# Attention of a four-block kernel: features in rows, parts and maxima placed by transfers, scores two pairs ahead

## The chip, the cores and the metric

The kernel runs on one core of a Trainium2 chip. The metric is the device time of one execution in microseconds (us). TensorE (PE) multiplies, VectorE (DVE), ScalarE (ACT) and GpSimd (POOL) work on SBUF and PSUM, and SyncE (SP) issues most transfers; each engine runs its own list of instructions in order, and they meet at semaphores.

## The reference

Input x is 4 batches of 512 tokens with 128 features. Four residual blocks follow each other; the change is in the first.

```python
x = x + attention(layernorm(x))      # 16 heads of 8 features, rope, causal mask
x = x + moe_ffn(layernorm(x))        # 8 experts, top 2, and a shared one, hidden 512
x = x + scan_block(layernorm(x))     # conv, gated linear recurrence
x = x + moe_ffn(layernorm(x))        # the same weights

q, k = rope(q), rope(k)              # t * cos + rot(t) * sin, per feature
scores = einsum('bhqd,bhkd->bhqk', q, k) / 8 + mask
out = softmax(scores) @ v            # then @ Wo.T + bo
```

## The kernel before

Attention works on 32 pairs of heads n, eight for each batch a. A head's queries and keys are float32 values split into bf16 parts, high, middle and low, six slots of 8 features each; a product over 48 rows is then as exact as wanted. A pair's two heads lie in the two halves of the partitions (rows 0 to 63 and 64 to 127 of the arrays `q1T` and `kT`, which the profile names `heads_arena`).

For a batch, PE first makes queries and keys with a token in each partition (L1228, `pre_queries_keys`). POOL (`rope`; for the first half of the first batch VectorE, `rope_first`) turns and splits them into `q_tok` and `k_tok`. PE transposes these (L1241, `pre_T`) in four steps a batch, half of the pairs of one of the two at a time, and ScalarE (keys, L944) and VectorE (queries, L1844) copy the results to `kT` and `q1T`.

For a pair, scores are made twice. First with a query in each row (`scores`, L1267, units S0, S1, S2): VectorE takes each row's maximum out of them (`row_max`, L1853) and `split_max` (L1863) writes it as two bf16 values beside the query's parts. The queries with the maximum are transposed again (`queries_with_max`, L1241) and copied to `q2T` by ScalarE (L901). Then transposed, with a key in each row (`scores_T`, L1292, units T0, T1, T2; 50 rows, since two carry the maximum against -1): ScalarE's exponentials read them (L908), and `weigh_values` (L1317) multiplies the result with values and ones into a PSUM bank kept for it. After every second pair ScalarE copies that bank (`take_weighed`, L913), PE folds and turns it (`weighed_T`, L1331, after five filler products at L1327 into an unused half), and VectorE divides (L1872, L1873). L1272 and L1297 add the mask.

PSUM units go round a ring of three slots (`RING = 3`) in the order that `ring_order` writes out. `give` makes PE wait until the unit three earlier has been read; `take` is the reader's side. A pair's order on PE is S0 and S1 of pair n+1, queries of n, value products of n-1, T0 of n, S2 of n+1, T1 of n, `weighed_T` for even n from 2 on, T2 of n, and then steps of the next batch. Each other engine has its own loop over the pairs, with other work between: VectorE splits expert weights (`take_low_weights`, L1908), POOL adds the bias and does rope.

SP issues the loads at the start: constants, the feed-forward block's weights (4.84 MB, L577, `ffn_in`), batches 2 and 3 and the scan's inputs; then it fills the row tables of the expert stage with 32 transfers (L588, 16 of 1 MB), stores the split weights and loads what comes later. POOL's scatter waits for all fills.

Of the kernel before, what the change touches and what calls it, by code (L numbers as in the profile page):

```python
# [22 lines left out]
MAX_AT = 6 * HD  # L23
# [22 lines left out]
STATS_IN = {0: 7, 1: 12}  # L46
TOPS_TO = [0, 2, 5, 8, 11, 14, 15] + [16] * (PAIRS - 6)
# [13 lines left out]
ROPE_STEPS = 5  # L61
# [12 lines left out]
def ring_order():  # L74

    order = [("xn", 0), ("qk", 0), ("v", 0), ("kT", 0, 0), ("qT", 0, 0)]
    order += [("S", 0, u) for u in range(3)]
    for n in range(PAIRS):
        a, p = divmod(n, HP)
        after = n + 1 < PAIRS  # L80
        if after:
            order += [("S", n + 1, 0), ("S", n + 1, 1)]
        order += [("T", n, 0)]
        if after:
            order += [("S", n + 1, 2)]
        order += [("T", n, 1)]
        if n >= 2 and n % 2 == 0:
            order += [("w", n // 2 - 1)]
        order += [("T", n, 2)]
# [4 lines left out]
        if n == 2:  # L94
            order += [("kT", 0, 1), ("qT", 0, 1)]
        if a + 1 < B:
            order += {0: [("xn", a + 1)], 1: [("qk", a + 1), ("v", a + 1)],
                      5: [("kT", a + 1, 0), ("qT", a + 1, 0)], 6: [("kT", a + 1, 1), ("qT", a + 1, 1)]}.get(p, [])
    return order + [("w", QUADS - 1), ("at", B - 1), ("wo", B - 1)]
# [145 lines left out]
def hybrid_block_kernel(nc, x_in, wqkv_in, wo_in, bo_in, w1_in, b1_in, w2_in, b2_in, wg_in, gate_rows_in,  # L245
# [3 lines left out]
    with ExitStack() as ctx:  # L249
# [8 lines left out]
        wqkv = sb("wqkv", [P, 3 * D])  # L258
# [13 lines left out]
        cos = sb("cos", [P, TT, 2, HD])  # L272
        sin = sb("sin", [P, TT, 2, HD])
# [36 lines left out]
        q_tok = sb("q_tok", [P, 2, TT, H, W2], BF16)  # L310
        k_tok = sb("k_tok", [P, TT, H, W2], BF16)
# [8 lines left out]
        q2T = sb("q2T", [P, 2, L], BF16)  # L320
# [41 lines left out]
        def part(t, at, shape, dt=F32):  # L362
# [17 lines left out]
        max_words = q_tok[:].bitcast(F32)[:, :, :, :, MAX_AT // 2]  # L380
        q_words_flat = q_tok[:].rearrange("p a t h w -> p (a t h w)").bitcast(F32)
# [18 lines left out]
        routeT4 = q_words_flat[0:X, 0:B * L].rearrange("p (a l) -> p a l", a=B)  # L400
        bias_tmp = heads_arena[:, 2048:2048 + 2 * P]
        q_words = q_tok[:].rearrange("p a t h w -> p (a t h w)").bitcast(F32)
# [4 lines left out]
        k_words = k_tok[:].rearrange("p t h w -> p (t h w)").bitcast(F32)  # L407
# [43 lines left out]
        roped = sem("roped")  # L451
        warm_ready = sem("warm_ready")
        rope_step = sem("rope_step")
        half_read = sem("half_read")
        split_done = sem("split_done")
        q2T_made = sem("q2T_made")
        q2T_ready = sem("q2T_ready")
# [56 lines left out]
        attn_loads = [(wqkv, wqkv_in), (cos, cos_in), (sin, sin_in), (fold, fold_in), (neg_eye, neg_eye_in), (mask_qk, mask_qk_in),  # L514
# [4 lines left out]
                      ]  # L519

# [49 lines left out]
        def _(sp):  # L570
            sp.dma_start(x_all[:, 0], x_dram[0]).then_inc(x_loaded[0], 16)
            sp.dma_start(ident[:], ident_dram).then_inc(ident_in, 16)
            for dst, src in attn_loads:
                sp.dma_start(whole(dst), src).then_inc(consts_in, 16)
            sp.dma_start(x_all[:, 1], x_dram[1]).then_inc(x_loaded[1], 16)
# [7 lines left out]
            for r in range(FFNS):  # L583
                for i in range(FILLS):
                    start = i * B * L if i < E else E * B * L + (i - E) * P
                    end = start + (B * L if i < E else P)
                    fill = grids[:, FILL_AT + 2 * i:FILL_AT + 2 * i + ROW // 2].bitcast(I32)
                    sp.dma_start(rows_dram[r].ap()[start:end, :].rearrange("(n p) d -> p n d", p=P),  # L588
                                 fill.unsqueeze(1).broadcast_to([P, (end - start) // P, ROW // 2])).then_inc(zeroed, 16)
            of_parts = weights_dram.ap().rearrange("(x p) (w f) -> p w x f", p=P, w=2)  # L590
# [3 lines left out]
            sp.wait_ge(roped, B)  # L594
# [62 lines left out]
            tiles(0)  # L657
            tiles(1)
# [7 lines left out]
        def _(pool):  # L666
# [8 lines left out]
            nc.gpsimd.memset(k_tok[:, :, :, MAX_AT:MAX_AT + 2], -1.0).then_inc(pads_set, 1)  # L675
            inverse_root(0)
            nc.gpsimd.memset(bias_rows[:].bitcast(I32), 0)
            nc.gpsimd.memset(ones[:], 1.0)
            pool.wait_ge(xna_ready, TT)
            nc.gpsimd.memset(v_flat[:], 0.0).then_inc(pads_set, 1)  # L680
            pool.wait_ge(pads_set, 4)
            nc.gpsimd.memset(v_tok[:, :, :, :, HD:HD + 1], 1.0)
            nc.gpsimd.memset(v_tok[:, :, :, :, 2 * VW + HD:2 * VW + HD + 1], 1.0).then_inc(pads_set, 1)
            nc.gpsimd.memset(q_tok[:, 1].bitcast(I32), 0)
# [18 lines left out]
            def by_head(t):  # L703
                return t.rearrange("p t (k h d) -> p t k h d", k=2, h=H)

            def rope(a, heads):

                qt = q_tok[:, a % 2]
                pool.wait_ge(slot_free[slot_of(("qk", a))], filled(("qk", a)))
                if a == 1:  # L710
                    pool.wait_ge(roped, 1)
                even, odd = slice(0, HD, 2), slice(1, HD, 2)
                many = heads.stop - heads.start
                for t in range(TT):
                    qk, c_to, s_to = (of[:, t, :].rearrange("p (k h d) -> p k h d", k=2, h=H)[:, :, heads] for of in (qk_sb, rope_c, rope_s))

                    def all_heads(table, part):
                        x = table[:, t, :, part]
                        return x.unsqueeze(2).broadcast_to([P, 2, many, x.shape[2]])

                    nc.gpsimd.tensor_tensor(c_to, qk, all_heads(cos, slice(0, HD)), ALU.mult)
                    for to, of in ((even, odd), (odd, even)):
                        ins = nc.gpsimd.tensor_tensor(s_to[:, :, :, to], qk[:, :, :, of], all_heads(sin, to), ALU.mult)
                if a == 0:
                    ins.then_inc(half_read, 1)
                    pool.wait_ge(half_read, 1)
                else:
                    link(ins)
                c_all, s_all = (of.rearrange("p t (k w) -> p (t k) w", k=2)[:, :, heads.start * HD:heads.stop * HD] for of in (rope_c, rope_s))
                link(nc.gpsimd.tensor_tensor(c_all, c_all, s_all, ALU.add))  # L730
                q32, k32 = (rope_c[:, :, k * D:(k + 1) * D].rearrange("p t (h d) -> p t h d", h=H)[:, :, heads] for k in range(2))
                qr, kr = (rope_s[:, :, k * D:(k + 1) * D].rearrange("p t (h d) -> p t h d", h=H)[:, :, heads] for k in range(2))

                def q_slot(n):
                    return qt[:, :, heads, n * HD:(n + 1) * HD]

                def k_slot(n):
                    return k_tok[:, :, heads, n * HD:(n + 1) * HD]

                if a == 1:  # L740
                    pool.wait_ge(slot_full[slot_of(("kT", 0, 1))], filled(("kT", 0, 1)))
                nc.gpsimd.tensor_copy(q_slot(0), q32)
                link(nc.gpsimd.tensor_copy(k_slot(0), k32))
                nc.gpsimd.tensor_tensor(qr, q32, q_slot(0), ALU.subtract)
                link(nc.gpsimd.tensor_tensor(kr, k32, k_slot(0), ALU.subtract))
                nc.gpsimd.tensor_copy(q_slot(1), qr)
                link(nc.gpsimd.tensor_copy(k_slot(1), kr))
                nc.gpsimd.tensor_copy(q_slot(2), q_slot(0))
                nc.gpsimd.tensor_copy(k_slot(3), k_slot(0))
                nc.gpsimd.tensor_copy(q_slot(4), q_slot(0))  # L750
                nc.gpsimd.tensor_copy(k_slot(5), k_slot(0))
                nc.gpsimd.tensor_copy(q_slot(3), q_slot(1))
                nc.gpsimd.tensor_copy(k_slot(2), k_slot(1))
                nc.gpsimd.tensor_tensor(q_slot(5), qr, q_slot(1), ALU.subtract)
                nc.gpsimd.tensor_tensor(k_slot(4), kr, k_slot(1), ALU.subtract).then_inc(roped, 1)
# [138 lines left out]
        def _(act):  # L894
# [69 lines left out]
            for n in range(PAIRS):  # L964
# [9 lines left out]
                if n == 2:  # L974
                    pre_keys(0, 1)
# [1403 lines left out]
```

## Time and profile before

| what | us |
|---|---|
| median of three runs | 597.05 |
| lowest and highest | 594.91, 601.01 |
| the profiled execution, its own time | 596.32 |
| its span | 594.3 |
| attention, about | 21 to 240 of the span |
| PE, DVE, ACT, POOL busy in the span | 506.6, 448.6, 351.7, 300.0 |

The profile is of one execution. Times in its rows count from the start of the span; a row gives start, duration, engine, source line, operation, output and input with shapes, and the number of instructions run together, and in brackets the idle time before it with what ended it.

### The profile page before, as it was taken

The numbers are of one execution on the slowest core, as the hardware profiler recorded it, in microseconds if no ns is written. First come the engines' busy times: TensorE is split into PE (matmuls) and PEld (weight loads), VectorE is DVE, ScalarE is ACT, GpSimd is POOL, SyncE is SP. The second block draws the span as 40 slices with busy tenths as digits, with TensorE's granted clock in tenths as the row PEclk, the third lists the DMA queues.
The fourth block names the chain that finished last, engine by engine and source line by source line (L and its number), as shares of the span: only waits on it lengthen the run. The fifth ranks groups of instructions, "written<-read, shape, count | busy, mean of one in ns | idle before, by whom it ended". The sixth has DMA issues, their size and how long they took to land.

```text
span 594.3 us, 14864 instructions
## 1 busy us (share of the span) xinstructions
PE 506.6 (85%) x5375; PEld 343.4 (58%) x5375; DVE 448.6 (75%) x1198; ACT 351.7 (59%) x498; POOL 300.0 (50%) x332
## 2 busy tenths in 40 slices
PE   7697889878989998767999999689999997999940
PEld 3355656555656565633568888324445553888840
DVE  5878775867596877877739988299899774799846
ACT  2355666657767766345728888144567680788830
POOL 7659003910580001878725677465354673368760
PEclk9889999989999999779989999987899897999985
DMA  7999999800041000011247975310000114686716
GB/s 236 310 201 200 205 206 200 129 1 1 2 162 47 2 2 2 1 36 43 67 127 224 280 226 165 108 61 0 2 28 11 35 42 120 201 257 209 251 49 203
DMA packets 77388, 69.13 MB, mean 116 GB/s; under 512 B 7725, under 2 KB 64678, under 8 KB 77062
## 3 DMA queue, kind: packets, MB, share of 16 engines
q1 hardware_dynamic: 69318, 56.20, 39.3%
q0 software_dynamic: 4544, 9.38, 4.4%
q10 hardware_dynamic: 3456, 2.62, 1.4%
q8 instruction: 44, 0.72, 0.5%
q14 instruction: 26, 0.21, 0.1%
HBM read 37.29 MB, written 30.88 MB: 115 GB/s over the span
## 4 chain that ended last, share of the span: by engine, by line
PE 30%; DVE 8%; POOL 4%; issue 3%; DMA 3%; ACT 2%; SPq 1%; POOLq 0%; DVEq 0%; ACTq 0%
PE ps L1559 8%; PE ps L1573 6%; PE ps L1574 3%; PE ps L1553 3%; POOL rows_dram L842 3%; PE ps L1429 2%; DMA arena<-y_dram 2%; PE ps L1547 1%; PE ps L1507 1%; DVE x_all L2149 1%; DVE x_all L2145 1%; PE ps L1645 1%; PE ps L1635 1%; DMA y_dram<-arena,goes_to 1%; DVE stats L1781 1%
## 5 line engine op out<-in xcount | busy, mean ns | idle before, releaser
L851 POOL DMA_INDIRECT y_dram<-arena,goes_to x78 | 92.8, 1190 | 63.1 <-DVE goes_to L2108 33.9
L908 ACT ACTIVATE probs<-ps 128x768 f32<-128x768 f32 (+1 forms) x96 | 82.7, 884 | 55.8 <-PE ps L1297 55.6
L1853 DVE TENSOR_REDUCE q_tok<-ps 128x2 f32<-128x256 f32 (+3 forms) x128 | 98.3, 818 | 21.5 <-PE ps L1272 21.1
L669 POOL TENSOR_TENSOR rstd<-var_eps,minus_half 128x4 f32<-128x4 f32 x16 | 18.1, 1130 | 127.9 <-DVE var_eps L1789 127.8
L842 POOL DMA_INDIRECT rows_dram<-probs,idx x64 | 68.2, 1065 | 24.7 <-issue 17.4
L1092 ACT ACTIVATE arena<-ps,up_back 128x512 f32<-128x512 f32 x78 | 53.5, 686 | 32.3 <-PE ps L1559 32.1
L1559 PE MATMUL ps<-arena 128*128 128x128 f16 x936 | 64.9, 219 | 0.1
L2120 DVE SCALAR_TENSOR_TENSOR probs<-arena,hid_scale,probs 128x512 f16<-128x512 f32 x78 | 58.6, 752 | 8.3 <-ACT probs L1097 4.2
L1559 PEld LDWEIGHTS ps<-arena 128*128 128x128 f16 x936 | 58.7, 97 | 10.1 <-issue 0.8
L1573 PE MATMUL ps<-w,probs 128*128 x312 | 59.9, 273 | 3.2 <-DVE probs L2120 3.1
L1097 ACT ACTIVATE probs<-arena,hid_scale 128x512 f16<-128x512 f32 x78 | 56.3, 722 | 2.6
L1574 PE MATMUL ps<-w,probs 128*128 x312 | 55.7, 219 | 0.0
L1429 PE MATMUL ps<-w,ident_f 128*128 128x512 f16 x144 | 42.6, 421 | 8.0 <-issue 3.7
L1267 PE MATMUL ps<-heads_arena 48*128 48x128 bf16 (+3 forms) x256 | 36.7, 305 | 13.4 <-DVE q_tok L1853 7.6
L1292 PE MATMUL ps<-q2T,heads_arena 50*128 50x512 bf16 (+3 forms) x256 | 37.9, 307 | 7.9 <-DVE q_tok L1853 3.5
L1317 PE MATMUL ps<-probs,v_tok 128*32 128x256 f32 (+3 forms) x512 | 41.9, 445 | 2.5 <-ACT probs L908 2.5
L2128 DVE TENSOR_REDUCE arena<-ps 128x128 f32<-128x256 f32 x78 | 33.1, 425 | 9.0 <-PE ps L1574 2.7
L1573 PEld LDWEIGHTS ps<-w,probs 128*128 128x128 f16 x312 | 30.5, 98 | 7.5 <-issue 4.8
L1272 PE MATMUL ps<-mask_qk,neg_eye 64*128 64x128 bf16 x512 | 34.4, 218 | 0.0
L1297 PE MATMUL ps<-mask_kq,neg_eye 64*128 64x128 bf16 x512 | 32.3, 218 | 0.0
L1048 ACT ACTIVATE arena<-ps,b,up_back 128x512 f32<-128x512 f32 x32 | 23.1, 772 | 15.5 <-PE ps L1487 7.8
L1429 PEld LDWEIGHTS ps<-w,ident_f 128*128 128x128 f16 x144 | 14.0, 105 | 29.9 <-issue 12.3
(265 smaller groups left out, 1142.3 us busy)
## 6 DMA issues: line engine op xcount, KB each, us to landing
arena<-weights_dram SPq DMA_DIRECT2D x78, 256.0 KB
rows_dram<-grids SPq DMA_DIRECT2D x16, 1040.0 KB, 17.1
qk_sb<-rows_dram SPq DMA_DIRECT2D x78, 65.0 KB
arena<-in_w SPq DMA_DIRECT2D x2, 2304.0 KB
weights_dram<-w SPq DMA_DIRECT2D x2, 1152.0 KB, 7.3
arena<-y_dram SPq DMA_DIRECT2D x16, 128.0 KB, 5.3
arena<-y_dram ACTq DMA_DIRECT2D x16, 128.0 KB, 5.4
y_dram<-arena,goes_to POOLq DMA_INDIRECT x78
```

Of the source, the lines that this page charges most:

```text
L842: nc.gpsimd.indirect_dma_start(rows_dram[r].ap(), bass.IndirectOffsetOnAxis(ap=idx[:, r, b, t, k:k + 1], axis=0), xrow_words_of(r, b)[:, t ...
L851: nc.gpsimd.indirect_dma_start(y_dram.ap(), bass.IndirectOffsetOnAxis(ap=goes_to[:, n % AT_GO:n % AT_GO + 1], axis=0), y_t[:, n % YT, :], ...
L908: nc.scalar.activation(probs[:, n % 2, :, PROB_AT[u]:PROB_AT[u] + size], ps[:, of:of + 2, 0:size], ACT.Exp).then_inc(slot_free[slot_of(("T ...
L1092: nc.scalar.activation(hid_t[:, n % HT, :], ps[:, of, :], ACT.Gelu, scale=up_back[:]).then_inc(bank_free[of], 1)
L1097: nc.scalar.activation(hid16_t[:, n % HT, 0, :], hid_t[:, n % HT, :], ACT.Identity, scale=hid_scale[:]).then_inc(high_t_ready, 1)
L1317: mm = pe.matmul(ps[group:group + OW, PV_BANK, j * P:L], v_flat[:, at_v:at_v + OW], probs[:, n % 2, h, at[j]:at[j] + L - P * j], start=(p ...
L1429: pe.matmul(ps[:, to, :], ident_f16[:], w1[:, 0, 0, :], start=True, stop=True, skip_group_check=True)
L1559: mm = pe.matmul(ps[:, to, c * P:(c + 1) * P], w1t[:, s % WT, w, c * P:(c + 1) * P], xgT[:, n % GT, v, :], start=False, stop=(v == 1), ski ...
L1573: pe.matmul(halves, hid16_t[:, n % HT, 0, c * P:(c + 1) * P], parts, start=(c == 0), stop=False, skip_group_check=True)
L1574: mm = pe.matmul(halves[:, 0, :], hid16_t[:, n % HT, 1, c * P:(c + 1) * P], parts[:, 0, :], start=False, stop=(c == C - 1), skip_group_che ...
L1853: ins = nc.vector.tensor_reduce(max_words[:, a % 2, t, 2 * p:2 * p + 2], ps[:, of:of + 2, o:o + keys], AX.X, ALU.max)
L2120: nc.vector.scalar_tensor_tensor(hid16_t[:, n % HT, 1, :], hid_t[:, n % HT, :], hid_scale[:], hid16_t[:, n % HT, 0, :], ALU.mult, ALU.subt ...
```

## The change

Weights for queries and keys are put in feature order beside a copy with neighbours exchanged (`wqkv` 5D wide), so that products come out with features in rows and rope needs no shuffle. The split parts are copied to their places in `q1T` and `kT` by 12 transfers a batch (128 KB each), in place of transposes and copies. VectorE's maxima are turned by one small transposition (`turn_max`), copied (`copy_max`), and placed by two transfers (`place_max`) into rows 62 and 63 of each half of `q1T`, which now serves both kinds of scores; `q2T` goes. Scores are made two pairs ahead. The value products stand between T1 and T2, and the turn of the weighed values behind T2, without fillers. Feed-forward loads are issued by ScalarE; fills become 80 transfers of 512 rows (260 KB) or 128, two a pair (one where parts are placed), the last 26 after the first expert tiles. The weights' store and late loads stand behind SP's loop. Layer norm and weight steps move two pairs back.

```diff
-ROPE_STEPS = 5
+XN_IN = {0: 1, 2: 2, 10: 3}
+Q_IN = {0: 1, 3: 2, 11: 3}
+K_IN = {1: 1, 4: 2, 12: 3}
+V_IN = {1: 1, 9: 2, 17: 3}
+SLOTS_IN = {4: (1, 0, 6), 5: (1, 6, 12), **{8 * b - 6 + i: (b, 3 * i, 3 * i + 3) for b in (2, 3) for i in range(4)}}
+FILL_ROWS = 4
+EARLY_FILLS = 2 * PAIRS - len(SLOTS_IN)
...
         def _(sp):
...
-            for dst, src in ffn_loads:
-                sp.dma_start(whole(dst), src).then_inc(ffn_in, 16)
+            def place(b, part, k, slot):
+                sp.dma_start((q1T, kT)[k][slot::HD, b % 2], parts[:, part, k, :]).then_inc(placed, 16)
...
+            def place_max(n):
+                a, p = divmod(n, HP)
+                sp.wait_ge(max_copied, n + 1)
+                for w in range(2):
+                    sp.dma_start(q1T[MAX_AT + w::W2, a % 2, p, :].rearrange("h (t k) -> h t k", t=TT),
+                                 max_rows[w::2, n % 2, :]).then_inc(max_placed[n % 2], 16)
...
             sp.wait_ge(ffn_in, 16 * len(ffn_loads))
+            filled_to = 0
+            for n in range(PAIRS):
+                place_max(n)
+                if n in SLOTS_IN:
+                    place_some(*SLOTS_IN[n])
+                for r, i, start, rows in fills[filled_to:filled_to + (1 if n in SLOTS_IN else 2)]:
+                    fill(r, i, start, rows)
+                filled_to += 1 if n in SLOTS_IN else 2
             sp.wait_ge(low_ready, PIECES)
             for w in range(2):
                 sp.dma_start(of_parts[:, w], w1[:, w]).then_inc(weights_stored, 16)
...
             tiles(0)
+            for r, i, start, rows in fills[EARLY_FILLS:]:
+                fill(r, i, start, rows)
             tiles(1)
...
-            nc.gpsimd.memset(q_tok[:, 0].bitcast(I32), 0)
-            nc.gpsimd.memset(k_tok[:].bitcast(I32), 0).then_inc(pads_set, 1)
+            nc.gpsimd.memset(v_flat[:], 0.0).then_inc(pads_set, 1)
+            nc.gpsimd.memset(kT[:, 0].rearrange("p a l -> p (a l)"), -1.0).then_inc(heads_set, 1)
             pool.wait_ge(pads_set, 2)
             inverse_root(0)
...
             pre_tokens(0)
+            first_parts()
+            for dst, src in ffn_loads:
+                nc.scalar.dma_start(whole(dst), src).then_inc(ffn_in, 16)
...
-                queries_with_max(n)
                 exps(n, 0)
...
+            def pre_rows(a, name):
+                to = give((name, a))
+                read_by(("xn", a))
+                at = 2 * D * ("q", "k").index(name)
+                for i in range(2):
+                    mm = pe.matmul(ps[:, to + i, :], wqkv[:, at + i * D:at + (i + 1) * D], xnT[:], start=True, stop=True)
+                mm.then_inc(slot_full[slot_of((name, a))], 1)
...
             def scores_T(n, u):
                 a, p = divmod(n, HP)
                 to = give(("T", n, u))
                 if u == 0:
-                    pe.wait_ge(q2T_ready, n + 1)
+                    pe.wait_ge(max_placed[n % 2], 32 * (n // 2 + 1))
...
             def weighed_T(g):
                 to = give(("w", g))
-                if g < QUADS - 1:
-                    for _ in range(5):
-                        pe.matmul(ps[:, to + 1, 0:2 * P], ident16[:], mask_qk[:].rearrange("p a b -> p (a b)"), start=True, stop=True,
-                                  skip_group_check=True)
                 pe.wait_ge(weighed_ready, g + 1)
...
+            for n in range(2):
+                for u in range(3):
+                    scores(n, u)
+            turn_max(0)
             for n in range(PAIRS):
                 a, p = divmod(n, HP)
-                after = n + 1 < PAIRS
-                if after:
-                    scores(n + 1, 0)
-                    scores(n + 1, 1)
-                queries_with_max(n)
+                ahead = n + 2 < PAIRS
+                if ahead:
+                    scores(n + 2, 0)
+                    scores(n + 2, 1)
+                if n + 1 < PAIRS:
+                    turn_max(n + 1)
+                scores_T(n, 0)
+                if ahead:
+                    scores(n + 2, 2)
+                scores_T(n, 1)
                 if n >= 1:
                     weigh_values(n - 1)
-                scores_T(n, 0)
-                if after:
-                    scores(n + 1, 2)
-                scores_T(n, 1)
+                scores_T(n, 2)
                 if n >= 2 and n % 2 == 0:
                     weighed_T(n // 2 - 1)
-                scores_T(n, 2)
...
             for n in range(PAIRS):
                 a, p = divmod(n, HP)
+                ahead = n + 2 < PAIRS
+                if ahead:
+                    row_max(n + 2, 0)
                 if n + 1 < PAIRS:
-                    for u in range(3):
-                        row_max(n + 1, u)
-                    split_max(n + 1)
+                    copy_max(n + 1)
+                if ahead:
+                    row_max(n + 2, 1)
+                    row_max(n + 2, 2)
+                    split_max(n + 2)
                 if n >= 2 and n % 2 == 0:
                     divide(n // 2 - 1)
...
-                if 12 <= n < 28:
-                    take_low_weights((n - 12) // PIECES, (n - 12) % PIECES)
+                if 14 <= n < 30:
+                    take_low_weights((n - 14) // PIECES, (n - 14) % PIECES)
```

## Rows read from the trace of the kernel before

**Rows 1.** Table of windows: from, to, length, PE, PEld, DVE, ACT, POOL busy, clock.
```profile
21.00:240.00 219.00, 187.57 (x2692) 128.25 (x2692) 164.92 (x314) 137.60 (x181) 81.13 (x118) 0.97 0.56 102
24.00:30.00 6.00, 3.53 (x35) 2.15 (x35) 4.57 (x9) 3.13 (x4) 5.64 (x12) 0.55 1.15 234
```

**Rows 2.** Timeline of PE: first and last T0.
```profile
26.39 0.61 PE L1292 MATMUL ps<-q2T,heads_arena 50*128 50x512 bf16 x2 [0.77 <-ACT q2T L901]
...
235.73 0.39 PE L1292 MATMUL ps<-q2T,heads_arena 50*128 50x512 bf16 x2
```

**Rows 3.** Timeline of PE, two late pairs.
```profile
217.09 0.23 PE L1267 MATMUL ps<-heads_arena 48*128 48x128 bf16 x2
...
218.19 1.28 PE L1317 MATMUL ps<-probs,v_tok 128*32 128x512 f32 x16
219.41 0.39 PE L1292 MATMUL ps<-q2T,heads_arena 50*128 50x512 bf16 x2
...
220.08 0.33 PE L1292 MATMUL ps<-q2T,heads_arena 50*128 50x384 bf16 x2
...
221.59 1.02 PE L1331 MATMUL ps<-fold,weighed 128*128 128x64 f32 x8
222.54 0.28 PE L1292 MATMUL ps<-q2T,heads_arena 50*128 50x256 bf16 x2
...
222.95 0.22 PE L1267 MATMUL ps<-heads_arena 48*128 48x128 bf16 x2
...
227.49 0.23 PE L1267 MATMUL ps<-heads_arena 48*128 48x128 bf16 x2
```

**Rows 4.** Timeline of DVE, the same stretch.
```profile
217.25 0.81 DVE L1908 SCALAR_TENSOR_TENSOR w<-arena,down_scale,w 128x576 f16<-128x576 f32 x1
217.98 1.88 DVE L1853 TENSOR_REDUCE q_tok<-ps 128x2 f32<-128x256 f32 x3
220.28 1.23 DVE L1853 TENSOR_REDUCE q_tok<-ps 128x2 f32<-128x1024 f32 x1 [0.42 <-PE ps L1272]
221.64 0.20 DVE L1863 TENSOR_TENSOR q_tok<-q_tok 128x8 bf16<-128x8 f32 x1
...
228.10 1.89 DVE L1853 TENSOR_REDUCE q_tok<-ps 128x2 f32<-128x256 f32 x3 [0.34 <-PE ps L1272]
```

**Rows 5.** Timeline of ACT, the same stretch.
```profile
219.95 1.02 ACT L908 ACTIVATE probs<-ps 128x1024 f32<-128x1024 f32 x1 [1.07 <-PE ps L1297]
220.87 0.58 ACT L913 COPY weighed<-ps 128x512 f32<-128x512 f32 x1
```

**Rows 6.** Timeline of the start, several engines.
```profile
2.50 1.80 POOL L673 MEMSET k_tok<- 128x2048 int32 x1
...
6.52 0.50 SPq L577 DMA_DIRECT2D wg<-in_wg  x1
...
7.93 2.30 POOL L680 MEMSET v_tok<- 128x2640 f32 x1 [0.95 <-DVE xn L1795]
...
9.02 1.97 PE L1228 MATMUL ps<-wqkv,xnT 128*128 128x256 f32 x8 [0.77 <-ACT xnT L917]
...
20.97 0.23 PE L1267 MATMUL ps<-heads_arena 48*128 48x128 bf16 x2 [1.52 <-DVE heads_arena L1844]
...
23.10 53.76 SPq L588 DMA_DIRECT2D rows_dram<-grids  x19
```

**Rows 7.** Timeline of PE, transposes of a half-batch of keys.
```profile
46.14 1.07 PE L1241 MATMUL ps<-ident,k_tok 128*128 128x128 bf16 x16
```

**Rows 8.** Waits from 21 to 240 us: waiting for, us in total, times, longest.
```profile
PE ps L1267 <- ACT heads_arena L944: 2.8, 5, 0.6
```

**Rows 9.** Timeline of DVE, a 512-wide operation.
```profile
212.68 0.69 DVE L1880 TENSOR_TENSOR x_all<-ps,x_all 128x512 f32<-128x512 f32 x1 [1.00 <-PE ps L1345]
```

**Rows 10.** DMA issues: a small load, with the us from issue to landing.
```profile
neg_eye<-in_neg_eye SPq DMA_DIRECT2D x1, 64.0 KB, 2.1
```

**Rows 11.** Timeline of DVE near the end of attention.
```profile
233.56 0.86 DVE L1781 BATCH_NORM_STATS2 stats<-x_all 128x6 f32<-128x128 f32 x4
```

More of the change, by code:

```diff
@@ L22 @@
 W2 = 64
-MAX_AT = 6 * HD
+MAX_AT = W2 - 2
 E = 8
@@ L93, in ring_order @@
             order += [("wo", a - 1)]
[L94 to L98, printed above, removed]
+        for name, steps in (("xn", XN_IN), ("q", Q_IN), ("k", K_IN), ("v", V_IN)):
+            if n in steps:
+                order += [(name, steps[n])]
     return order + [("w", QUADS - 1), ("at", B - 1), ("wo", B - 1)]
@@ L519, in hybrid_block_kernel @@
                       ]
+        fills = []
+        for r in range(FFNS):
+            fills += [(r, i, i * B * L + j * FILL_ROWS * P, FILL_ROWS * P) for i in range(E) for j in range(B * L // (FILL_ROWS * P))]
+            fills += [(r, i, E * B * L + (i - E) * P, P) for i in range(E, FILLS)]
         def xf_of(r, b):
@@ L581, in _, with fill, place_some @@
                 sp.dma_start(whole(dst), src).then_inc(scan_in, 16)
-            sp.wait_ge(ffn_in, 16 * len(ffn_loads))
[L583 to L590, printed above, removed]
+            def place_max(n):
[4 more added lines that the diff above has]
+                                 max_rows[w::2, n % 2, :]).then_inc(max_placed[n % 2], 16)
+            def fill(r, i, start, rows):
+                of = grids[:, FILL_AT + 2 * i:FILL_AT + 2 * i + ROW // 2].bitcast(I32)
+                sp.dma_start(rows_dram[r].ap()[start:start + rows, :].rearrange("(n p) d -> p n d", p=P),
+                             of.unsqueeze(1).broadcast_to([P, rows // P, ROW // 2])).then_inc(zeroed, 16)
+            def place_some(b, start, end):
+                sp.wait_ge(heads_set, 4)
+                for part, k, slot in PLACINGS[start:end]:
+                    sp.wait_ge(parts_ready, PARTS * (b - 1) + part + 1)
+                    place(b, part, k, slot)
+            of_parts = weights_dram.ap().rearrange("(x p) (w f) -> p w x f", p=P, w=2)
+            sp.wait_ge(ffn_in, 16 * len(ffn_loads))
+            filled_to = 0
[6 more added lines that the diff above has]
+                filled_to += 1 if n in SLOTS_IN else 2
+            assert filled_to == EARLY_FILLS
             sp.wait_ge(low_ready, PIECES)
@@ L701, in link @@
                 pool.wait_ge(pool_step, steps[0])
[L703 to L755, printed above, removed]
@@ new lines, in rope_first @@
+                ready = (q_parts, first_k_parts)
+                for k, name in enumerate(("q", "k")):
+                    of = take((name, 0))
+                    scale = (1.0 / HD, 1.0)[k]
+                    nc.vector.scalar_tensor_tensor(x[:, k], ps[:, of, :], scale, cos, ALU.mult, ALU.mult)
+                    nc.vector.scalar_tensor_tensor(rest[:, k], ps[:, of + 1, :], scale, sin, ALU.mult, ALU.mult
+                                                   ).then_inc(slot_free[slot_of((name, 0))], 1)
+                    dve.wait_ge(slot_free[slot_of((name, 0))], filled((name, 0)))
+                    nc.vector.tensor_tensor(x[:, k], x[:, k], rest[:, k], ALU.add).then_inc(first_step, 1)
@@ L1848, in row_max @@
+                for k in range(2):
+                    dve.wait_ge(ready[k], 1)
+                    nc.vector.tensor_tensor(rest[:, k], x[:, k], parts[:, 0, k, :], ALU.subtract).then_inc(first_step, 1)
+                for k in range(2):
+                    dve.wait_ge(ready[k], 2)
+                    nc.vector.tensor_tensor(parts[:, 2, k, :], rest[:, k], parts[:, 1, k, :], ALU.subtract).then_inc(ready[k], 1)
             def row_max(n, u):
@@ L2334, in shape_constants, with row_orders @@
     }
+def row_orders():
+    rows = np.arange(D).reshape(HP, 2, HD).transpose(1, 2, 0)
+    swapped = rows[:, np.arange(HD) ^ 1]
+    return rows.ravel(), swapped.ravel()
 def kernel(**inputs):
```

393 lines of the change are left out of this document (185 added, 208 removed).

## The prediction

> **What bounds the kernel now.** I read the table of windows first. From 21 to 240 us, the attention, TensorE is busy 187.6 of 219 us, VectorE 165 and ScalarE 138 [rows 1]: no engine is full, so the order of waits sets the time. The first transposed score product starts at 26.39 and the last at 235.73 [rows 2]. These 31 intervals take 209.3 us, and the rest of the kernel, some 360 us, is almost untouched. Next I laid the timelines of two late pairs side by side, TensorE [rows 3], VectorE [rows 4], ScalarE [rows 5]. The first scores start at 217.09, 222.95 and 227.49: an even pair, which carries a turn of the weighed values, takes 5.86 us and an odd one 4.54, together 10.4. The reader sees a chain on TensorE: scores, queries with their maxima, 1.28 us of value products, transposed scores; then it waits for an exponential (1.02) or for the copy of the weighed values (0.58). VectorE's maxima lie beside it, since their scores were issued before the value products. 15.5 times 10.4 is 161.2 us; the other 48 us of the 209.3 are the preparation of batches and what it disturbs.
>
> **The change: the pair loop.** Units share three slots in ring order, and a unit waits until the one three earlier has been read. In the new order, S0, S1, T0, S2, T1, T2, unit T1 waits for the maxima of S1, and the value products now stand behind T1. The scores of the next pair stand behind T2. So the maxima no longer run beside the value products, although the scores are two pairs ahead. The new chain of an odd pair: S0 start to its first maximum 0.6 (227.49 to 228.10); maxima of S0 and S1 1.88 and the new copy of the turned maxima between them about 0.2 (the 128x8 split takes 0.20; as a copy out of PSUM it could take a little more), so 2.1 [rows 4]; to T1 0.1 (bounds 0 and the 0.2 between 219.86, where the maxima end, and 220.08); T1 0.3; value products 1.2 from their start to that of the next product; T2 0.4 (222.54 to 222.95) [rows 3]. Sum 4.7, where it was 4.5. In an even pair the ring makes S0 wait for T1 and S1 for T2, but S0 stands behind the turn on TensorE: 0.6 + 2.1 + 0.1 + 0.3, then products to the end and the ScalarE copy with a step either side 2.0, turn to next product 0.95, sum about 6.0, where it was 5.9. T2 hides behind the copy. The third maximum (1.23) ends before the next S0, so it costs nothing. The removed query transposes, ScalarE's copy of them and the filler products ran beside these waits, and are worth nothing here.
>
> Over the loop: 15 odd at 4.7, 14 even at 6.0, n=0 at 4.7 and n=30, which has no scores ahead, about 3.8: 163.0 us. VectorE's divide ends an even pair late, and the weights step behind it (0.73, 217.25 to 217.98 [rows 4]) then stands before the maxima: 8 of these, 5.8 us. Preparation: features arrive in rows, so for seven half-batches two groups of 16 transposes (1.07 each [rows 7]) and a wait of some 0.8 (TensorE's waits for ScalarE's copies of them alone: 2.8 us in 5 [rows 8], and VectorE's copies as well) go: 7 x 2.9 = 20. Query and key products are two groups, each as long as the one before (1.97 [rows 6]), so three batches add 5.9. 48 - 20 + 6 = 34. After the long wait at the start (below) TensorE comes back at the lower level: granted clock 0.55 from 24 to 30 us [rows 1], 1.2 rather than 2.4 GHz; I put 2 us on it. Loop: 163.0 + 5.8 + 34 + 2 = 204.8, against 209.3: **-4.5 us**.
>
> **The start.** SP now waits for all feed-forward loads before its loop, and the loop's first job is to place the maxima of pair 0, which T0 of pair 0 waits for. Queued behind SP's wait are therefore all placements of maxima, those of later batches, and the fills. The loads themselves have moved from SP to ScalarE's queue, behind the first split parts. When does that queue reach them? The two POOL fills ahead of the first root grow: before 2 x 1.80; after 2.30 and a bf16 fill of 4096 elements, at the 0.88 ns per element of the 2048-element row 3.6 (if the rate goes by bytes, 1.8) [rows 6]: the root, hence the products, comes about 1.05 us later (bounds -0.8 and +1.05), at 10.1. Queries end at 12.0, keys at 14.0; the wider weights and tables, first on SP's queue, are there by then. VectorE then takes three 512-wide operations of 0.69 [rows 9] for the keys (to 16.2, after those of the queries), four to split (to 19.0), ScalarE's 512-wide casts (0.58 [rows 5]) between them. The last placement on ScalarE is issued by 19.5. Before, the loads were issued from 6.52 and had all landed by 23.10, when the fills behind that wait begin [rows 6]: 16.6 us. So the gate opens near 36.1; two placements of maxima at 0.5 an issue (the first load's row) and 2.1 to land (the 64 KB load's time [rows 10]) give T0 at 39.2: **+12.8 us**. Without the gate: placements landed 21.6, then the 5.4 us from first scores to T0 of before (20.97 to 26.39), less transposes and copy 1.2, plus one maximum, copy and placement 3.9, so 29.7, +3.3. That is the lower end.
>
> In the loop placements of maxima cost nothing as I read it: they are wanted about 5.6 us after the first scores of a pair; copied at 2.7, they have some 3 us, and about 1.2 more that T0 can slip before it moves T1, against 1.0 + 2.1 us of issue and landing. If they land late, every us beyond that is paid 31 times. What stands ahead of them on the queue is two fills of 260 KB a pair, where before 1 MB fills ran unhindered.
>
> The 64 KB row is the only price the trace has for a small transfer; its pieces are 512 bytes, and those of the maxima 256, which no row shows. The Trainium skill ("DMA: Bandwidth & Descriptors", Specifications) says that pieces under 512 bytes make the DMA read, modify and write. By that the landing would be longer; an estimate of twice 2.1 would take up the slack and pass it by a few tenths, some 5 us over 31 pairs. The sum stays with the row.
>
> **The end.** The last divide and the layer norms of the next stage began 2.2 us before the last transposed products (233.56 against 235.73 [rows 2, 11]). The turn of quad 14 now follows T2 and the divide follows it, so VectorE begins these norms about 1.0 us after T0 of the last pair: **+3.2** (bounds 0, if something else is late, and 3.2). The weights' store and late loads wait for the end of SP's loop; VectorE's long normalisation covers them, at most 1 us beyond it. Removing the rest of the fills from the start to after the first expert tiles costs nothing: the engines of the DMA are nearly idle there in the page's slices.
>
> Net: +12.8 - 4.5 + 3.2 = +11.5. The profiled execution took 596.3 (a span of 594.3 and 2.0 around it), 0.7 below the median of 597.05; with the sum made against it I forecast **608 us**. Its own range is 597 to 614: the gate's lower end takes 9.5 off, and 6 above is the weights' stores, the maxima a little late, or the slower of the small bounds together.
>
> **Rivals.** First, *look-ahead pays in full*: scores two pairs ahead, if VectorE frees its slots in time, leave TensorE only its own work. Summed from [rows 3], an odd pair is then about 3.5 and an even one 4.85, 8.35 against 10.4: 15.5 x 2.05 = 31.8 less, with preparation 14 less, and start and end still +16.0, 2 for the lower clock and the weights steps hidden: 596.3 - 31.8 - 14 + 16.0 + 2 = 568.5. For it: 31 us of idle TensorE in [rows 1]. Against: the ring has three slots whatever the distance, and T1 stands before the value products. Second, *the gate does not bind*: the loads land early, or run faster without other traffic; then the start is +3.3 and the time 596.3 + 3.3 - 4.5 + 3.2 = 598, no change. Third, slower: *the clock falls in the loop*. TensorE would wait some 1.2 us of each 4.7, and the filler products that stood in the waits are gone. If the granted clock drops, the value products and scores of each pair double; even at half of the pairs that is 16 x 1.5 = 24 us, giving 632; it decides from about one pair in three. Late maxima give the same time. For it: 0.55 from 24 to 30 us, where TensorE is busy 3.5 of 6 us; against: 0.97 over the whole stage with TensorE at 86% [rows 1].
>
> **How the numbers follow.** Forecast 0.55, look-ahead 0.20, gate open 0.14, clock or late maxima 0.11. The three runs of before spread from 594.9 to 601.0, so 1% is about what can be told. Faster by over 1% is look-ahead and a little of the gate case with a shorter loop: 0.24. Within 1% (591 to 603) is most of the open gate and the lower third of the forecast: 0.25. Slower: 0.51. The range takes the forecast with its bounds (597 to 614), the open gate, and reaches halfway to the outer cases: 577 to 622.
>
> **What would show it.** First transposed product near 39, with its TensorE wait ending at a placement of SP, and SP waiting for loads until 36. Late pairs 4.7 and 6.0 apart, with T1 released by VectorE's maxima and the value products directly behind. No transposes of queries and keys. The granted clock stays near 0.97. The prediction is wrong if pairs come under 4.3 on average (the ring does not bind), if T0 starts before 33, or if T0 itself waits for placements in most pairs.

## The result: 3.7% slower, and the profile after

The changed kernel takes 620.7 us (median of ten runs, 617.4 to 624.0) against 598.5 (ten runs, 594.9 to 601.5): a ratio of 1.0374, 95% interval 1.0334 to 1.0413. The forecast was slower, 608, 11 us above the median that it started from (597); the measured step is 22 us. The sign was right, the size was half.

The rows read as in the part before the prediction: S0 to S2 are the scores with queries in rows, T0 to T2 the transposed ones, a turn is `weighed_T`, the gate is SP's wait for the feed-forward loads. The two profiled executions can be laid over each other at three points: T0 of the first pair, T0 of the last, the end. The timeline of TensorE after:

```profile
44.53 0.61 PE L1300 MATMUL ps<-heads_arena 64*128 64x512 bf16 x2 [9.74 <-DMA heads_arena<-max_rows]
...
258.19 0.39 PE L1300 MATMUL ps<-heads_arena 64*128 64x512 bf16 x2
```

Against [rows 2], the first is 18.1 us late (44.53 - 26.39; forecast 12.8) and the last 22.5. The 31 intervals between take 213.7 us instead of 209.3, so +4.3 where -4.5 was forecast. The norms of the next stage begin 0.9 us after the last T0 (259.07), as forecast 1.0, where they began 2.2 ahead of it [rows 11]: +3.1. VectorE's row:

```profile
259.07 0.86 DVE L1786 BATCH_NORM_STATS2 stats<-x_all 128x6 f32<-128x128 f32 x4
```

From that last T0 to the end it is 366.3 us after and 358.6 before; in the profiles of the experiments below the same part takes 360.3 to 365.8, with 362 in the middle, so some 4 us of the profiled execution, which at 626.3 lies above all ten timed runs, are probably not of the change. The two profiles are 30 us apart and the medians 22, so a part read from one pair of profiles is good to a few us only.

Where the start goes, from the timeline, SP's and ScalarE's queues:

```profile
17.11 5.82 SPq L597 DMA_DIRECT2D heads_arena<-q_words  x9
...
20.42 2.14 ACTq L934 DMA_DIRECT2D heads_arena<-q_words  x3
22.59 0.79 ACTq L989 DMA_DIRECT2D wg<-in_wg  x1
...
26.33 0.43 SPq L611 DMA_DIRECT2D conv<-in_conv  x1
...
42.15 1.24 SPq L617 DMA_DIRECT2D heads_arena<-max_rows  x2
```

SP is done with its loads at 26.8 and waits until 42.15 for the feed-forward weights; only then do the first maxima go out, though they were copied at 32. That is the gate, 6.0 us later than the forecast 36.1: the loads are issued from 22.6 instead of 19.5, and they take 19.6 us to land instead of the 16.6 read from before.

Two late pairs on TensorE, to be held against [rows 3]:

```profile
193.00 0.22 PE L1273 MATMUL ps<-heads_arena 62*128 62x128 bf16 x2
...
194.08 0.39 PE L1300 MATMUL ps<-heads_arena 64*128 64x512 bf16 x2
...
195.67 0.34 PE L1300 MATMUL ps<-heads_arena 64*128 64x384 bf16 x2 [0.48 <-DVE max_words L1827]
...
196.05 1.28 PE L1325 MATMUL ps<-probs,v_tok 128*32 128x512 f32 x16
...
198.14 1.08 PE L1335 MATMUL ps<-fold,weighed 128*128 128x64 f32 x8 [0.32 <-ACT weighed L946]
199.15 0.23 PE L1273 MATMUL ps<-heads_arena 62*128 62x128 bf16 x2
...
200.08 0.39 PE L1300 MATMUL ps<-heads_arena 64*128 64x512 bf16 x2
...
201.56 0.39 PE L1273 MATMUL ps<-heads_arena 62*128 62x512 bf16 x2 [0.97 <-DVE max_words L1827]
...
205.61 0.39 PE L1300 MATMUL ps<-heads_arena 64*128 64x512 bf16 x2
```

and VectorE in between:

```profile
199.76 0.81 DVE L1886 SCALAR_TENSOR_TENSOR w<-arena,up_scale,w 128x576 f16<-128x576 f32 x1
200.48 1.02 DVE L1827 TENSOR_REDUCE max_words<-ps 128x2 f32<-128x256 f32 x2
201.41 0.20 DVE L1842 COPY max_rows<-ps 16x128 bf16<-16x128 bf16 x1
201.55 2.07 DVE L1827 TENSOR_REDUCE max_words<-ps 128x2 f32<-128x768 f32 x2
```

This is the chain of the forecast. T1 (195.67) waits for VectorE's maxima, the value products come right behind it, and the next scores behind T2 and the turn. From T0 to T0 it is 6.00 us with a turn (194.08 to 200.08) and 5.53 without (200.08 to 205.61), where a weight step (199.76) stands before the maxima. In e6 below, which takes the step away there, it is 4.81, and 4.67 from first scores to first scores (207.75 to 212.42), as the forecast counts it:

```profile
207.75 0.23 PE L1273 MATMUL ps<-heads_arena 62*128 62x128 bf16 x2
...
208.68 0.39 PE L1300 MATMUL ps<-heads_arena 64*128 64x512 bf16 x2
...
212.42 0.22 PE L1273 MATMUL ps<-heads_arena 62*128 62x128 bf16 x2
...
213.49 0.39 PE L1300 MATMUL ps<-heads_arena 64*128 64x512 bf16 x2
```

That is the forecast 4.7.

The loop is long in its first half. Of the 31 intervals the third is the longest, from 62.41 to 75.48: 13.1 us. TensorE, VectorE and POOL there:

```profile
66.62 1.08 PE L1335 MATMUL ps<-fold,weighed 128*128 128x64 f32 x8 [0.31 <-ACT weighed L946]
69.16 0.30 PE L1245 MATMUL ps<-ident,xn 128*128 128x128 f32 x1 [1.47 <-DVE xn L1800]
70.17 0.33 PE L1245 MATMUL ps<-ident,xn 128*128 128x128 f32 x1 [0.71 <-DVE xn L1800]
72.37 0.47 PE L1245 MATMUL ps<-ident,xn 128*128 128x128 f32 x1 [1.87 <-DVE xn L1800]
73.47 0.47 PE L1245 MATMUL ps<-ident,xn 128*128 128x128 f32 x1 [0.62 <-DVE xn L1800]
```
```profile
68.23 5.18 DVE L1800 TENSOR_SCALAR xn<-x_all,mean,rstd 128x128 f32<-128x128 f32 x4
```
```profile
66.58 2.35 POOL L762 TENSOR_TENSOR rope_c<-rope_c,rope_s 128x1024 f32<-128x1024 f32 x1
68.99 1.04 POOL L764 CAST q_words<-rope_c 128x1024 bf16<-128x1024 f32 x1
70.11 2.12 POOL L766 TENSOR_TENSOR rope_s<-rope_c,q_words 128x1024 f32<-128x1024 f32 x1
72.29 1.04 POOL L767 CAST q_words<-rope_s 128x1024 bf16<-128x1024 f32 x1
```

The normalisation of batch 2, four small operations, takes 5.18 us; alone they take 1.11 (in e5 and e10 below). Each part reaches TensorE 0.14 to 0.23 us after the end of one of POOL's operations (68.93, 70.03, 72.23, 73.33). VectorE is held while POOL works, and all seven of rope's operations are now 1024 wide (1.04 to 2.36 us). In the kernel before one of a batch's was 1024 wide and the others 128 to 512 (0.6 to 1.2 us). There the normalisation of batch 1 also stood beside rope, among copies of 256 elements (0.40 us each), and took 1.49:

```profile
29.34 1.49 DVE L1795 TENSOR_SCALAR xn<-x_all,mean,rstd 128x128 f32<-128x128 f32 x4
```

### The profile page after: what moved, and what is told of

The parts are those of the page before. It is cut to its first block and busy times, and to the rows that moved or that the text cites. A ratio compares the mean times of both kernels' runs of the same rounds, so it can differ in the third digit from the quotient of the medians.

```text
span 624.5 us, 14184 instructions
## 1 busy us (share of the span) xinstructions
PE 508.3 (81%) x4965; PEld 324.9 (52%) x4965; DVE 446.8 (72%) x1206; ACT 326.0 (52%) x465; POOL 269.1 (43%) x244
## 5 line engine op out<-in xcount | busy, mean ns | idle before, releaser
L1827 DVE TENSOR_REDUCE max_words<-ps 128x2 f32<-128x256 f32 (+3 forms) x128 | 98.9, 811 | 41.3 <-PE ps L1278 41.0
L861 POOL DMA_INDIRECT rows_dram<-probs,idx x64 | 66.2, 1035 | 26.2 <-issue 18.3
L1300 PE MATMUL ps<-heads_arena 64*128 64x512 bf16 (+3 forms) x256 | 39.6, 318 | 24.2 <-DVE max_words L1827 13.4
L1273 PE MATMUL ps<-heads_arena 62*128 62x128 bf16 (+3 forms) x256 | 38.6, 319 | 21.7 <-DVE max_words L1827 17.9
L1325 PE MATMUL ps<-probs,v_tok 128*32 128x256 f32 (+3 forms) x512 | 45.4, 476 | 1.0 <-ACT probs L941 0.9
L1278 PE MATMUL ps<-mask_qk,neg_eye 64*128 64x128 bf16 x512 | 36.1, 226 | 0.0
L1579 PEld LDWEIGHTS ps<-w,probs 128*128 128x128 f16 x312 | 30.5, 98 | 7.5 <-issue 4.7
L1305 PE MATMUL ps<-mask_kq,neg_eye 64*128 64x128 bf16 x512 | 33.9, 226 | 0.0
L1300 PEld LDWEIGHTS ps<-heads_arena 64*128 64x128 bf16 x256 | 12.7, 96 | 39.8 <-DVE max_words L1827 18.5
```

Of the source, the lines that this page charges most:

```text
L861: nc.gpsimd.indirect_dma_start(rows_dram[r].ap(), bass.IndirectOffsetOnAxis(ap=idx[:, r, b, t, k:k + 1], axis=0), xrow_words_of(r, b)[:, t ...
L1300: pe.matmul(ps[:, to + h, o:o + size], kT[rows, a % 2, p, j * P:(j + 1) * P], q1T[rows, a % 2, p, j * P:L], start=True, stop=False)
L1579: pe.matmul(halves, hid16_t[:, n % HT, 0, c * P:(c + 1) * P], parts, start=(c == 0), stop=False, skip_group_check=True)
L1827: ins = nc.vector.tensor_reduce(max_words[:, n % 2, :, t], ps[:, of:of + 2, o:o + keys], AX.X, ALU.max)
```

## The experiments

Ratios are to the kernel before, run again beside each experiment; the changed kernel is at 1.0374. Differences in us are of medians. Edits are to the changed kernel.

**e1: the gate.** Take the wait off the first maxima.

```diff
-            sp.wait_ge(ffn_in, 16 * len(ffn_loads))
...
             for n in range(PAIRS):
                 place_max(n)
+                if n == 2:
+                    sp.wait_ge(ffn_in, 16 * len(ffn_loads))
```

(The fills of pairs 0 and 1 follow at pairs 2 and 3.)

> The wait for the feed-forward loads and the first fills move behind the placement of the maxima of pairs 0 to 2; nothing else changes. Theory (the gate holds the whole loop): the first transposed product, at 44.5 us in the changed kernel, comes near 35, since the maxima of pair 0 are copied near 32 and the placement takes some 3; the time falls by 7 to 10 us against the changed kernel, to about 612. Rival (the gate only covers other work that is late anyway, such as the next batch's preparation): T0 is earlier, but the tenth pair starts within 3 us of where it did, and the time stays at 618 to 621.

618.8 us (617.2 to 622.3), ratio 1.0317, 1.0256 to 1.0379: 1.9 us less by the medians, 3.4 by the ratios, whose intervals overlap. T0 came only 4.0 us earlier, at 40.53, and the last T0 at 255.05, 3.1 earlier. The theory's 35 and its gain do not hold; the time is the rival's, but for another reason than cover. The timelines of SP and TensorE:

```profile
30.56 22.32 SPq L617 DMA_DIRECT2D heads_arena<-max_rows  x6
```
```profile
40.53 0.61 PE L1302 MATMUL ps<-heads_arena 64*128 64x512 bf16 x2 [7.36 <-DMA heads_arena<-max_rows]
```

The first placement (two transfers of 2 KB), issued at 30.56, took some 9 us to land with the 4.8 MB of loads under way on the other queue; the DMA engines' busy share was 0.82 from 30.5 to 40.5. The start as a whole comes earlier or later from profile to profile: SP's first placement of parts is issued at 17.11 after and at 15.92 in e1. Counted from it, T0 is at 27.4 after and at 24.6 in e1, so the wait was some 3 of the 18 us.

**e4 and e8: the loads in the way.** e4 has ScalarE issue the loads ahead of `first_parts()`; e8 is e1 with the loads issued behind `exps(0, 2)`.

> ScalarE issues the feed-forward loads before the first parts, right after its copy of the tokens at about 10 us, instead of at 22.6; the wait stays where the change put it. Theory now (of the 18 us by which T0 was late, about 4 are the wait itself and the rest the loads in the way of the first placement): the loads are in by about 29, T0 comes near 35 to 37, 8 us earlier, and the time falls by 5 to 8 us to about 614. Rival (the loads then stand in the way of the placements of the first batch's parts, which the first scores wait for): first scores at 30 or later instead of 26.8, T0 near 40, time 617 to 621.

> As e1, and ScalarE issues the feed-forward loads only after the exponentials of pair 0, so that nothing large moves while the maxima of pair 0 are placed. Theory (in e1 the placement, issued at 30.6, landed 9 us later because the 4.8 MB of loads were in the way): T0 starts 3 to 4 us after that issue, near 34, and it is now pair 1 or 2 that waits. Rival (a placement of maxima takes 9 us by itself): T0 near 40 as in e1.

e4: 619.7 us (618.6 to 627.4), ratio 1.0399, 1.0331 to 1.0466, no gain. The loads now hold up the parts of batch 0, as the rival had it; TensorE's first scores, at 26.82 after:

```profile
33.20 0.29 PE L1273 MATMUL ps<-heads_arena 62*128 62x128 bf16 x2 [10.43 <-DMA heads_arena<-q_words]
```

e8, one run of 615.4: with nothing in the way the placement is quick.

```profile
31.36 17.06 SPq L617 DMA_DIRECT2D heads_arena<-max_rows  x6
```
```profile
33.89 0.61 PE L1303 MATMUL ps<-heads_arena 64*128 64x512 bf16 x2
```

T0 starts 2.5 us after the issue, with the DMA engines' busy share at 0.01 (31.3 to 34.0). SP's first placement of parts is issued at 16.46 here, so that T0 is at 17.4 from it. So of 18.1 us the wait is 2.8 (after to e1), the loads beside the placement 7.2 (e1 to e8), and 7.5 to 8.1 stay (33.89 against 26.39, or with after's later start). What these are was not taken apart. In the rows stand longer fills on POOL, five warming products ahead of the queries, nine placements that SP issues one behind the other until 22.9, and the placed maxima. Two us come back as a longer first interval (12.6 instead of 10.4), since the loads then meet pair 1.

**e2: value products ahead of T0 again.**

```diff
+                if n >= 1:
+                    weigh_values(n - 1)
                 scores_T(n, 0)
...
                 scores_T(n, 1)
-                if n >= 1:
-                    weigh_values(n - 1)
```

> The value products go back in front of T0, all else as changed. Theory (three slots with the maxima of S1 ahead of T1 and the products behind it set the pair): the maxima run beside the products again, late odd pairs fall from 4.7 to about 4.1 and even ones from 6.0 to about 5.1, 0.75 us in each of some 29 pairs, about 20 us less: near 600. Rival one (VectorE's own work or the clock sets the pair): pairs within 0.2 us of 4.7 and 6.0, time within 4 us of 620. Rival two (waits for exponentials take the place): pairs near 4.5 and 5.8, about 6 us less.

600.1 us (596.3 to 602.1), ratio 1.0006, 0.9972 to 1.0039: 20.6 us less, all that the change had cost. The 31 intervals take 193.1 us instead of 213.7. Late odd pairs fall from 5.53 to 4.65 and even ones from 6.01 to 5.21, with a weight step in each, which VectorE now does beside the products; two pairs with steps fall from 11.5 to 9.86, 0.83 a pair, as expected in the sum though not in its parts. TensorE's waits over the loop, after and then in e2 (us in all, times, longest):

```profile
PE ps L1273 <- DVE max_words L1827: 16.5, 20, 2.3
PE ps L1300 <- DVE max_words L1827: 13.4, 28, 0.5
```
```profile
PE ps L1300 <- ACT probs L941: 7.5, 17, 0.5
...
PE ps L1300 <- DVE max_words L1827: 5.3, 11, 0.5
PE ps L1273 <- DVE max_words L1827: 4.1, 9, 1.2
```

The waits for maxima fall from 29.9 to 9.4, and 7.5 us of waits for exponentials appear in their place. The granted clock stays where it was, 0.87 from 45 to 150 us (0.88 after), so the 20.6 us are not the clock's. Against the kernel before, the loop of e2 is 16.2 us shorter (193.1 and 209.3): the rest of the change does gain in the loop, and the later start, 16.5 us in this profile (T0 at 42.84), takes that up.

**e3: the filler products again.** The five products that the diff removes from `weighed_T` come back.

> The five filler products come back ahead of the turn of the weighed values, all else as changed. Clock theory (the loop is long because TensorE's granted clock, 0.88 from 44 to 156 us, fell without them): clock at 0.95 or more there, time lower by 5 us or more. Ring theory: the fillers stand partly in the wait for ScalarE's copy and partly on the path, clock at most a little higher, time equal or up to 6 us higher.

622.9 us (619.5 to 624.7), ratio 1.0367, 1.0307 to 1.0427: no change. The granted clock from 45 to 150 us is 0.88 as without them, and the loop is 216.0, 2.3 longer: 0.1 us for each turn (6.11 instead of 6.01) and a little scatter. The fillers are not what keeps the clock.

**e5 and e10: the normalisation under rope.** e5 moves batch 2 in `XN_IN`, `Q_IN`, `K_IN` to pairs 5, 6, 7; e10 keeps the pairs and lets POOL wait:

```diff
-            rope(1)
             add_bias(2)
+            rope(1)
             rope(2)
```

> The preparation of batch 2 (normalise, queries, keys) moves from pairs 2, 3, 4 to pairs 5, 6, 7. Theory (VectorE's normalisation, 5.2 us at 68 us instead of 1.2, is slow because POOL does rope of batch 1 then, and TensorE waits for it): the 13.1 us step from pair 2 to 3 becomes about 8, the normalisation takes 1.3, and the time falls by 3 to 5 us. Rival (the cost moves along, or POOL's rope of batch 2 is then too late for its placements): no change, or up to 5 us more.

> POOL adds the bias of batch 2 before its rope of batch 1 instead of after it; that step waits for VectorE's normalisation of batch 2, so the two no longer run at the same time. All pairs keep their steps. Theory (each of the four parts of the normalisation waits for the end of one of POOL's 1024-wide operations, 2.1 to 2.4 us each): the normalisation takes 1.1 us instead of 5.2, the step from pair 2 to 3 falls from 13.1 to about 8.5, time 3 to 5 us lower, unless rope, now some 10 us later, delays the placements of batch 1. Rival (the pair itself is long, as it has the transposes of the batch and half-clock products): the step stays above 11, no change in time.

e5: 612.7 us (610.6 to 615.0), ratio 1.0224, 1.0170 to 1.0278: 8 us less, more than expected. The third interval falls from 13.1 to 6.2 us, and the 31 intervals take 205.1 instead of 213.7. e10: 625.9 us (624.8 to 627.9), ratio 1.0448, 1.0383 to 1.0512, slower. Its third interval is 8.2 and the normalisation

```profile
67.20 1.11 DVE L1800 TENSOR_SCALAR xn<-x_all,mean,rstd 128x128 f32<-128x128 f32 x4
```

as the theory had it, but the fourth is 14.9 instead of 7.1 (POOL and TensorE):

```profile
81.18 2.12 POOL L769 TENSOR_TENSOR q_words<-rope_s,q_words 128x1024 bf16<-128x1024 f32 x1
```
```profile
84.47 0.61 PE L1300 MATMUL ps<-heads_arena 64*128 64x512 bf16 x2 [7.88 <-ACT q_words L956]
```

ScalarE may copy the queries of batch 2 only when POOL has finished rope of batch 1 (83.3), and until then the ring's slot is held, which T0 of pair 4 needs. So the slow normalisation under rope is shown; putting rope later is not the way out of it. Of the 8 us of e5 the normalisation itself is 4.1 (5.18 to 1.11; e10's third interval falls by 4.9). The rest is not taken apart; part of it is probably the clock, which is 0.67 from 69.0 to 75.4 us, while TensorE waits for the four parts, and 0.63 to 79.0, where T0 takes 0.61 us instead of 0.39.

**e6: weight steps in odd pairs only**, two at a time.

> VectorE's weight steps, one a pair from pair 14 on, are done two at a time in odd pairs only, where VectorE waits about 0.5 us before the next scores. Theory (a step behind the divide of an even pair stands on the chain, 0.73 each, 5.8 in all, and one in an odd pair is hidden): late two-pair sums fall from 11.5 to about 11.0, 8 times, 3 to 4 us less, near 617. Rival (they are hidden in both): no change, or up to 4 us more, as the second step of an odd pair is uncovered.

615.7 us (614.3 to 616.0), ratio 1.0283, 1.0233 to 1.0332: 5 us less. The interval behind an even pair's weight step falls from 5.53 to 4.81, and the other rises from 6.01 to 6.15: 0.58 less, eight times 4.6. That moves the steps and does not remove them; against it the 5.8 us of the forecast for exposed steps were about right.

**e11: scores one pair ahead**, with the products first as in e2; loops and ring order follow the kernel before, maxima are still placed.

> As e2 (value products first, 600.1), but scores only one pair ahead as in the kernel before; the maxima are still turned, copied and placed by transfers. Theory (the second pair of distance is what hides the turn, the copy and some 3 us of placement): T0 of every pair waits for its placement, 1 to 2 us a pair, time 630 to 650. Rival (the distance was not needed once the products stand first): within 5 us of 600.

633.7 us (two runs, 632.1 and 635.3), ratio 1.0584, 1.0500 to 1.0668, 33 us above e2. TensorE's waits from 45 us on:

```profile
PE ps L1300 <- DMA heads_arena<-max_rows: 42.6, 29, 11.7
```

The 11.7 are the start; the other 28 waits, 30.9 us, are nearly all of the 33. T0 waits for its placement in almost every pair, 1.1 us in the mean. Late in the loop a placement issued at 255.90 has its T0 at 258.08: 2.2 us with both issues. So the distance of two pairs does hide the placements, as the diff has it.

**e7 and e9: together.** e7 is e2, e5, e4 and e1; e9 is e2, e5 and e8.

> Value products ahead of T0 (e2), batch 2 prepared at pairs 5 to 7 (e5), loads issued before the first parts and their wait behind the third pair's maxima (e4, e1). Theory (the three costs are separate, so their gains add): 620.7 - 20.6 - 8.0 - 6 to 8 = 584 to 587, below the kernel before (598). Rival (with the products in front the normalisation under POOL's rope no longer counts, or the start is bound by the placements): 592 to 600.

> Value products ahead of T0 (e2), batch 2 prepared at pairs 5 to 7 (e5), and the start of e8 (loads only after the exponentials of pair 0, their wait behind the third pair's maxima). Theory (in e7 the early loads held up the parts of batch 0 by 7 us, so that its T0 came at 40.9 as in e4): T0 near 34, some 2 us of it lost again while the loads pass pair 1, so 4 to 5 us below e7's 586.1: 581 to 582. Rival (the loads now stand in the way of the maxima of pairs 1 and 2, as much as they did before): 585 to 588.

e7: 586.1 us (584.6 to 587.3), ratio 0.9791, 0.9754 to 0.9828. e9: 584.1 us (580.6 to 584.8), ratio 0.9743, 0.9693 to 0.9792. Both beat both kernels; between the two the intervals overlap. The gains of e2 and e5 add, and a little more: the 31 intervals are 180.4 in e7 (40.87 to 221.29), where 213.7 less the 20.6 of e2 and the 8.6 of e5 would be 184.5, and the granted clock from 45 to 150 us is 0.98. In e9 T0 comes at 34.10, 6.8 earlier than in e7, but the first interval is 13.7 instead of 9.3, so that most of that is lost to pair 1.

## Why the prediction was half right

- **The chain of a pair** held in each step. Odd pairs 4.7 and even ones 6.0, measured 4.81 without a weight step (e6; 4.67 between first scores) and 6.01; T1 behind the maxima, the products uncovered; the weight steps exposed (e6). T0 waited for a placement once only, at the start (below), as forecast. e2 shows the order of the value products to be what the pair turns on: it takes back 20.6 us. The first rival, that looking two pairs ahead pays in full, falls with it: it had 3.5 and 4.85 a pair. Its argument from the three slots fits the waits, but no run has another number of slots. e11 shows what the distance is worth instead, some 33 us with the products first, nearly all of it as cover for the placements.
- **The sum of the preparation failed.** I put it at 34 us, 48 - 20 + 6, and the loop at 204.8; the loop was 213.7, so that by difference (213.7 less 163.0, 5.8 and 2) the preparation took 43. e5, which only moves batch 2, takes the loop to 205.1; that this is so near the forecast 204.8 is in part luck, since the terms for the clock and the weight steps were not measured apart. I had counted what leaves TensorE and what comes to it, but not that the normalisation of batch 2, moved from pair 8 to pair 2, would now run beside POOL's rope of batch 1, and that rope's operations are now all 1024 wide, up to 2.36 us. Each of its four parts comes out behind the end of one of them. The Trainium skill ("SBUF — State Buffer", Terms) has it that VectorE and GpSimd share a port pair, held for a whole instruction, so that the loser is blocked; by that rule each of the four parts waits for one of POOL's operations, and the trace agrees: 5.18 us instead of 1.11, with ends at POOL's ends.
- **The start was right in kind and too small**, 12.8 us against 18.1. In the sum the gate's time was off: the loads were issued 3.1 us later than worked out and took 3.0 longer to land, and the placement behind the gate took 2.4 instead of 3.1. Issued later, since I passed over five warming products, 2.34 us together, ahead of the queries, and over ScalarE's own three placements (20.42 to 22.56) ahead of the loads; why they take longer to land no run shows. What the gate costs was misjudged too: without it I had +3.3 left, but e1 has +14.1, since the loads then stand beside the placement, for which I took 2.1 us to land wherever it stood. My second rival, an open gate with no loss, is not borne out even in e8: 7.5 us stay.
- **The end** began as forecast, +3.1 against +3.2; no experiment isolates it.
- **The clock.** Table of windows, after and then before (clock, DMA share and GB/s are the last three numbers):

```profile
44.50:156.10 111.60, 89.25 (x1006) 50.37 (x1006) 75.32 (x154) 49.40 (x63) 37.67 (x23) 0.88 0.32 87
156.10:258.20 102.10, 81.15 (x1169) 50.60 (x1168) 70.28 (x131) 59.47 (x80) 8.92 (x5) 0.98 0.29 79
```
```profile
26.40:128.80 102.40, 87.38 (x1204) 60.13 (x1208) 75.31 (x143) 60.85 (x78) 49.89 (x73) 0.94 1.05 172
```

  It was lower in the first half, 0.88 against 0.94 before, where the prediction had it stay near 0.97. But the fillers do not bring it back (e3), and e5, with the same products and fewer waits, has 0.93 from 43 to 151 us. It is low behind the long waits; the forecast of 2 us for it was not taken apart from them. TensorE's granted clock after the first long wait is 0.50 from 44.0 to 53.8 us, the level of 1.2 GHz, and a group of four products takes 3.75 us there (50.04) against 1.98 at 58.66, where it is 1.00. That fall is hardly new, since the loop before began at 0.50 too (26 to 34 us); the falls behind later waits are, such as 0.67 and 0.63 about the normalisation (e5). The third rival's 632 lies as near to 620.7 as the forecast does, but its reason is not what cost the time: e2 has the same clock and takes back 20.6, and late placements show in one wait only.
- **256-byte pieces.** The Trainium skill ("DMA: Bandwidth & Descriptors", Specifications) has the DMA read, modify and write pieces under 512 bytes; the extra time that the prediction estimated from this does not show: 2.2 us from issue to use in e11, both issues included, where a 64 KB load took 2.1 to land [rows 10]. The 5 us of that estimate were summed wrongly besides: 1.0 and twice 2.1 us pass the some 3 and 1.2 of slack by 1 us a pair, over 30 us in all.

## What to carry to other kernels

When units share a ring of buffers, write down for each unit which reader frees its slot; looking further ahead brings nothing if long work stands between the scores and the unit that needs the slot, and moving that work (here the value products) was worth more than any other edit. When steps are moved, look at what the other engines do at the new place: a normalisation of 1.1 us became 5.2 beside POOL. And a tiny transfer on the critical path must not meet bulk loads, even on another queue.

## What was not expected of the hardware

A placement of two times 2 KB, 2.5 us from issue to the product that uses it when the DMA engines are free (e8, busy share 0.01), takes 10 us beside 4.8 MB of loads on another engine's queue (e1: 30.56 to 40.53, busy share 0.82). The first batch's 12 parts of 128 KB met the same loads in e4, and the first scores came at 33.2 instead of 26.8. VectorE's 128x8 split also goes from 0.17 us to 1.88 beside POOL's 1024-wide operations (at 93.40 in the profile after), whereas two of its maxima out of PSUM took 2.07 beside them (at 63.15) as well as alone.
